# Splitting 192 channels as 128 + 64 instead of 96 + 96 in the projections of an attention block, with queries and keys made in one step

### What is the reference?

```python
h = tokens(x)                                     # (4, 256, 192), three gathered levels, fused
h = concatenate([cls_tok, h], axis=1)             # (4, 257, 192)
# attention, 8 heads of 24 channels
xn = _layernorm(h, axis=-1)
qkv = (xn @ w_qkv).reshape(B, N, 3, H, Dh).transpose(2, 0, 3, 1, 4)
q, k, v = (qkv[0], qkv[1], qkv[2])
attn = jnp.einsum('bhqd,bhkd->bhqk', q, k) * scale
attn = jax.nn.softmax(attn, axis=-1)
out = jnp.einsum('bhqk,bhkd->bhqd', attn, v)
h = h + (out.transpose(0, 2, 1, 3).reshape(B, N, C) @ w_proj + b_proj)
# feed-forward: each token goes to the expert of its highest router score
route = softmax(_layernorm(h) @ router_w + router_b)
h = h + max_prob * (silu(xe @ w1[e]) * (xe @ w2[e]) @ w3[e])
```

### Which lines change?

Each part of the channels is now 128 + 64 (channels 0 to 127 and 128 to 191). The 64 rows of the second part lie in SBUF twice, on partitions 0 to 63 and 64 to 127; for the turned tokens a further matmul against the identity makes the second copy. The queries and keys of a group are made in one step: first the two 64-row remainders, one on rows 0 to 63 and one on rows 64 to 127, into two banks, then the two products over 128 rows. The values of an image's two halves are made in the same way. In the plan each `k` moves one step earlier, beside its `q`, and from image 2 on the two `v` of an image stand in the earlier of their two steps. The small products of the class token and of the weights follow the new split; some of them write to another bank.

```diff
@@ -150,12 +149,12 @@
         lw0, lb_sb = wfx[:, 3 * C:3 * C + L0], wfx[:, 3 * C + L0:3 * C + L0 + 3]
         lb0_rep = sb("lb0_rep", [EMB, B * N2])
         bf_sb = sb("bf_sb", [1, C])
-        wqk_sb = sb("wqk_sb", [KH, 2, 2, G, P])
-        wvx_sb = sb("wvx_sb", [KH, 2, CX])
+        wqk_sb = sb("wqk_sb", [P, 3, G, P])
+        wvx_sb = sb("wvx_sb", [P, 2, CX])
         wqt_sb = sb("wqt_sb", [P, G, C])
         wproj_sb = sb("wproj_sb", [P, G, CE])
-        wpt_sb = sb("wpt_sb", [KH, 2, G, P])
-        rw_sb = sb("rw_sb", [KH, 2, E])
+        wpt_sb = sb("wpt_sb", [P, 2, G, P])
+        rw_sb = sb("rw_sb", [P, 2, E])
         rb_sb = sb("rb_sb", [P, E])
         wup_sb = sb("wup_sb", [P, E * 3 * HID])
         w3_sb = sb("w3_sb", [P, E * HC * C])
...
@@ -341,23 +340,22 @@
         scored = [(0, 1), (2, 3)] + [(s + 2,) for s in range(2, STEPS - 2)] + [(), ()]
         exped = [(), ()] + [((s - 2) ^ 1,) for s in range(2, STEPS - 2)] + [(12, 13), (14, 15)]
 
+        PART = (P, REST)
+        REST_OF = [slice(0, REST), slice(REST, P)]
+
         FIRST = [("xt", 0), ("xt", 1), ("q", 0), ("k", 0), ("xt", 2), ("xt", 3), ("q", 1), ("k", 1)]
         PLAN = [[] for _ in range(STEPS)]
-        PLAN[0] += [("q", 2), ("v", 0), ("v", 1)]
-        PLAN[1] += [("k", 2), ("nt", 0)]
-        PLAN[1] += [("xt", 4), ("xt", 5)]
-        PLAN[2] += [("q", 3), ("nt", 1)]
-        PLAN[2] += [("xt", 6), ("xt", 7)]
-        PLAN[3] += [("k", 3), ("v", 2), ("v", 3)]
+        PLAN[0] += [("q", 2), ("k", 2), ("v", 0), ("v", 1)]
+        PLAN[1] += [("nt", 0), ("xt", 4), ("xt", 5)]
+        PLAN[2] += [("q", 3), ("k", 3), ("nt", 1), ("xt", 6), ("xt", 7)]
+        PLAN[3] += [("v", 2), ("v", 3)]
         for n in range(2, GROUPS):
-            PLAN[2 * n] += [("q", n + 2)] * (n + 2 < GROUPS) + [("nt", n)] * (n + 1 < GROUPS)
-            PLAN[2 * n + 1] += [("k", n + 2)] * (n + 2 < GROUPS)
+            PLAN[2 * n] += [("q", n + 2), ("k", n + 2)] * (n + 2 < GROUPS) + [("nt", n)] * (n + 1 < GROUPS)
         for b in range(B):
             late = b + 1 == B
             PLAN[4 * b + 1 - late] += [("cs", b)]
             if b >= 2:
-                PLAN[4 * b - 1 - 2] += [("v", 2 * b)]
-                PLAN[4 * b - 1 - 1] += [("v", 2 * b + 1)]
+                PLAN[4 * b - 1 - 2] += [("v", 2 * b), ("v", 2 * b + 1)]
             PLAN[4 * b + 3] += [("ct", b)] * (not late)
         for n in range(GROUPS - 2):
             PLAN[min(2 * n + 4, n + 9)] += [("pv", n)]
...
@@ -425,14 +423,12 @@
             sp.dma_start(idx_sb[:, :], idx).then_inc(idx_in, 16)
             sp.dma_start(table.rearrange("p c n -> p (c n)"), runs0).then_inc(table_in, 16)
             sp.dma_start(wfx[:, :], wft).then_inc(wft_in, 16)
-            sp.dma_start(wvx_sb[:, :, 0:C], wv.rearrange("(p t) n -> p t n", t=2)).then_inc(wqkv_in, 16)
-            sp.dma_start(wqk_sb[:, :, :, :, :].rearrange("p t w g m -> p t (w g m)"),
-                         wqk.rearrange("(p t) n -> p t n", t=2)).then_inc(wqkv_in, 16)
+            sp.dma_start(wvx_sb[:, :, 0:C], wv.rearrange("p (t n) -> p t n", t=2)).then_inc(wqkv_in, 16)
+            sp.dma_start(wqk_sb[:, :, :, :].rearrange("p w g m -> p (w g m)"), wqk).then_inc(wqkv_in, 16)
             sp.dma_start(lwt_sb[:, :, :].rearrange("p g e -> p (g e)"), lwt).then_inc(lwt_in, 16)
             sp.dma_start(wqt_sb[:, :, :], wqt).then_inc(wqkv_in, 16)
-            sp.dma_start(wpt_sb[:, :, :, :].rearrange("p t g m -> p t (g m)"),
-                         wpt.rearrange("(p t) n -> p t n", t=2)).then_inc(rout_w_in, 16)
-            sp.dma_start(rw_sb[:, :, :], rw.rearrange("(p t) n -> p t n", t=2)).then_inc(rout_w_in, 16)
+            sp.dma_start(wpt_sb[:, :, :, :].rearrange("p t g m -> p (t g m)"), wpt).then_inc(rout_w_in, 16)
+            sp.dma_start(rw_sb[:, :, :].rearrange("p t e -> p (t e)"), rw).then_inc(rout_w_in, 16)
             sp.dma_start(rb_sb[:, :], rb.broadcast_to([P, E])).then_inc(rout_w_in, 16)
             sp.dma_start(wproj_sb[:, :, 0:C], wproj).then_inc(attn_w_in, 16)
             sp.dma_start(tok_l[L0:P, :, :, :].rearrange("p b h n -> p (b h n)"), interp2).then_inc(int2_in, 16)
...
@@ -693,8 +689,9 @@
             pe.wait_ge(k_in, 16)
             pe.wait_ge(clsn, 1)
             pe.wait_ge(run_hot_ready, 2)
-            for t in range(2):
-                last = pe.transpose(bank[5][0:KH, t * B:(t + 1) * B], xn1c[:, t:C:2], ident[0:B, 0:B])
+            pe.transpose(bank[5][:, 0:B], xn1c[:, 0:P], ident[0:B, 0:B])
+            pe.transpose(bank[5][0:REST, B:2 * B], xn1c[:, P:C], ident[0:B, 0:B])
+            last = mm(bank[5][REST:P, B:2 * B], xn1c[:, P:C], ident[0:B, 0:B], True, True)
             last.then_inc(cls_t, 1)
 
             pick_runs(2)
...
@@ -707,21 +704,24 @@
             pe.wait_ge(cls_ev, 1)
             pe.wait_ge(prep, 5)
             for t in range(2):
-                mm(bank[6][:, 0:G * P], xcp[:, t, :], wv_pad[:, t, :, :].rearrange("p h d -> p (h d)"), t == 0, t == 1)
+                m = PART[t]
+                mm(bank[6][:, 0:G * P], xcp[0:m, t, :], wv_pad[0:m, t, :, :].rearrange("p h d -> p (h d)"), t == 0, t == 1)
             for i in range(2 * G):
-                for t in range(2):
-                    mm(bank[6][:, G * P + 2 * i:G * P + 2 * i + 2], wqk_sb[:, t, i // G, i % G, :],
-                       xt1[:, t, 0:2, N], t == 0, t == 1)
+                w, g = divmod(i, G)
+                out = bank[6 - w][:, G * P + 2 * g:G * P + 2 * g + 2]
+                mm(out, wqk_sb[:, w, g, :], xt1[:, 0, 0:2, N], True, False)
+                mm(out, wqk_sb[REST_OF[w], 2, g, :], xt1[REST_OF[w], 1, 0:2, N], False, True)
             pe.wait_ge(rout_w_in, 16 * 3)
             for t in range(2):
-                last = mm(bank[6][0:KH, 300:300 + E], k[0:KH, K_ONE:K_ONE + KH], rw_sb[:, t, :], t == 0, t == 1)
+                m = PART[t]
+                last = mm(bank[6][:, 300:300 + E], k[0:m, K_ONE:K_ONE + P], rw_sb[0:m, t, :], t == 0, t == 1)
             last.then_inc(vcls_mm, 1)
 
             pick_runs(4)
             pe.wait_ge(px2_ev, 1)
             pe.wait_ge(lwt_in, 16)
             for g in range(G2):
-                last = mm(bank[5][0:EMB, 0:B * N2], lwt_sb[:, G1 + g, :], px2t[:, :, g, :], g == 0, g == G2 - 1)
+                last = mm(bank[4][0:EMB, 0:B * N2], lwt_sb[:, G1 + g, :], px2t[:, :, g, :], g == 0, g == G2 - 1)
             last.then_inc(e2_mm, 1)
 
             pick_runs(5)
...
@@ -788,26 +789,33 @@
                     last = mm(dst, k[:, at:at + P], f1[:, b // 2, :], False, True)
                 last.then_inc(tok_mm, 1)
 
-            def queries_or_keys(kind, n, dst):
+            def queries_and_keys(n, of_k):
 
                 b, g = divmod(n, G)
+                out = (SPARE["q", n], of_k)
                 pe.wait_ge(xt1_ev, HALVES * (b + 1))
-                for t in range(2):
-                    last = mm(dst[:, 0:S], wqk_sb[:, t, 0 if kind == "q" else 1, g, :], xt1[:, t, b, :], t == 0, t == 1)
-                last.then_inc(q_mm if kind == "q" else k_mm, 1)
+                for w in range(2):
+                    mm(out[w][:, 0:S], wqk_sb[REST_OF[w], 2, g, :], xt1[REST_OF[w], 1, b, :], True, False)
+                for w, signal in ((0, q_mm), (1, k_mm)):
+                    mm(out[w][:, 0:S], wqk_sb[:, w, g, :], xt1[:, 0, b, :], False, True).then_inc(signal, 1)
 
             def turn_tokens(n, dst):
                 pe.wait_ge(xn1_ready, n + 1)
-                for t in range(2):
-                    last = pe.transpose(dst[0:KH, t * P:(t + 1) * P], xn1[:, n, t:C:2], ident)
+                pe.transpose(dst[:, 0:P], xn1[:, n, 0:P], ident)
+                pe.transpose(dst[0:REST, P:2 * P], xn1[:, n, P:C], ident)
+                last = mm(dst[REST:P, P:2 * P], xn1[:, n, P:C], ident, True, True)
                 last.then_inc(xt1_t, 1)
 
-            def values_of(n, dst):
+            def values_of(n, of_last):
                 b, half = divmod(n, HALVES)
+                if half == 0:
+                    return
+                out = (SPARE["v", n - 1], of_last)
                 pe.wait_ge(xt1_ev, n + 1)
-                for t in range(2):
-                    last = mm(dst[:, 0:CX], xt1[:, t, b, half * P:(half + 1) * P], wvx_sb[:, t, :], t == 0, t == 1)
-                last.then_inc(v_mm, 1)
+                for i in range(HALVES):
+                    mm(out[i][:, 0:CX], xt1[REST_OF[i], 1, b, i * P:(i + 1) * P], wvx_sb[REST_OF[i], 1, :], True, False)
+                for i in range(HALVES):
+                    mm(out[i][:, 0:CX], xt1[:, 0, b, i * P:(i + 1) * P], wvx_sb[:, 0, :], False, True).then_inc(v_mm, 1)
 
             def class_scores(b, dst):
 
...
@@ -949,8 +957,7 @@
 
             work = {
                 "xt": (turn_tokens, xt1_ev), "v": (values_of, v_ev),
-                "q": (lambda n, dst: queries_or_keys("q", n, dst), q_ev),
-                "k": (lambda n, dst: queries_or_keys("k", n, dst), k_ev),
```

(55 more changed lines are left out.)

### What did one profiled run look like?

The page is one execution under the profiler, slowest core; times in us unless marked ns, Lnnn a source line. Parts: engine busy times, 40 slices in busy tenths (PEclk is TensorE's granted clock), DMA queues, the critical chain, the costliest instruction groups (busy, mean ns, idle before and its releaser), DMA issues. The chain is left out here.

```text
span 184.8 us, 3505 instructions
## 1 busy us (share of the span) xinstructions
PE 168.1 (91%) x1204; PEld 115.0 (62%) x1204; DVE 104.5 (57%) x345; ACT 68.4 (37%) x188; POOL 53.0 (29%) x81
## 2 busy tenths in 40 slices
PE   7999999889979999999999999877899999999940
PEld 3989887687747857667656646642366666665430
DVE  6789535295566475665998887847133333332320
ACT  2140022326326645335364651541343344443320
POOL 5877776042110101101204132460022202222222
PEclk9999999999999999999999999999999999999995
DMA  5991001199999999999101000021222999000000
GB/s 182 261 229 22 5 6 5 32 296 270 258 262 277 201 364 409 407 410 397 63 4 45 0 22 25 9 80 36 57 63 55 331 390 386 18 21 21 21 22 15
DMA packets 17951, 27.61 MB, mean 149 GB/s; under 512 B 2235, under 2 KB 13997, under 8 KB 17930
## 3 DMA queue, kind: packets, MB, share of 16 engines
q1 hardware_dynamic: 16114, 24.58, 43.4%
q0 software_dynamic: 1632, 2.07, 4.2%
q10 hardware_dynamic: 184, 0.69, 1.0%
HBM read 18.41 MB, written 9.11 MB: 149 GB/s over the span
## 5 line engine op out<-in xcount | busy, mean ns | idle before, releaser
L648 PE MATMUL psum<-wup_sb,area 64*128 64x512 f32 (+1 forms) x64 | 24.3, 629 | 1.4 <-ACT area L1103 1.4
L1454 DVE TENSOR_REDUCE nmax<-psum 128x2 f32<-128x512 f32 x32 | 20.4, 684 | 8.7 <-PE psum L648 8.7
L631 POOL DMA_INDIRECT out<-area,y_row x10 | 9.9, 990 | 47.4 <-DVE area L1675 33.2
L516 POOL DMA_INDIRECT area<-pix,idx_sb x22 | 21.3, 967 | 7.3 <-issue 6.0
L1186 ACT ACTIVATE area<-psum 128x512 f32<-128x512 f32 x32 | 17.2, 597 | 16.6 <-PE psum L648 16.6
L648 PE MATMUL psum<-heads,wqk_sb 96*128 96x257 f32 (+1 forms) x80 | 19.5, 371 | 0.7 <-ACT heads L1103 0.5
L648 PE MATMUL psum<-heads 32*128 32x256 f32 x256 | 18.5, 399 | 1.6 <-DVE nmax L1454 1.6
L1103 ACT ACTIVATE area<-psum 128x256 f32<-128x256 f32 (+6 forms) x27 | 13.1, 488 | 15.0 <-PE psum L1013 5.9
L1666 DVE TENSOR_TENSOR area<-area,psum 128x512 f32<-128x512 f32 x10 | 6.9, 688 | 20.2 <-ACT area L1265 19.2
L648 PE MATMUL psum<-w_sb,wup_sb 128*128 128x192 f32 x80 | 17.2, 367 | 0.0
L648 PEld LDWEIGHTS psum<-heads,wqk_sb 96*128 96x128 f32 x80 | 12.9, 189 | 6.1 <-issue 4.0
(11 more groups left out here) (191 smaller groups left out, 271.3 us busy)
## 6 DMA issues: line engine op xcount, KB each, us to landing
routed_rows<-empty SPq DMA_DIRECT2D x8, 882.0 KB, 13.3
wup_sb<-wup SPq DMA_DIRECT2D x8, 768.0 KB, 14.1
w_sb<-w SPq DMA_DIRECT2D x8, 384.0 KB, 15.4
heads<-wup SPq DMA_DIRECT2D x4, 768.0 KB, 5.2
heads<-w SPq DMA_DIRECT2D x4, 384.0 KB, 5.7
area<-routed_rows SPq DMA_DIRECT2D x7, 98.0 KB, 1.9
k<-consts ACTq DMA_DIRECT2D x1, 660.5 KB, 4.1
wqk_sb<-wqk SPq DMA_DIRECT2D x1, 384.0 KB, 6.7
```

The costliest lines, as they stand in the source:

```text
L516: pool.indirect_dma_start(out=dst, out_offset=None, in_=src, in_offset=bass.IndirectOffsetOnAxis(ap=idx_sb[:, col:col + 1].bitcast(U32), a ...
L631: pool.indirect_dma_start(out=out, out_offset=bass.IndirectOffsetOnAxis(ap=y_row[:, i:i + 1].bitcast(U32), axis=0), in_=y[:, i, :], in_off ...
L648: return pe.matmul(dst, lhs, rhs, start=first, stop=last)
L1454: dve.tensor_reduce(nmax[:, head // HG % 2, :, head % HG], S_BANK[head][:, :].rearrange("p (i n) -> p i n", i=HALVES), AX_X, ALU.max, nega ...
```

### How fast was the old version?

| what | value |
|---|---|
| time, median of 3 runs | 189.5 us (186.73, 190.41, 189.5) |
| the profiled execution: own time / span | 186.98 us / 184.8 us |
| busy over the span: TensorE, its weight loads, VectorE, ScalarE, GpSimd | 168.1, 115.0, 104.5, 68.4, 53.0 us |
| 43.0 to 62.3 us (attention steps 0 to 3 and what leads to them): TensorE, VectorE, ScalarE busy | 17.57, 10.70, 10.63 us of 19.3 |
| 62.3 to 78.0 us (steps 4 to 7) | 15.39, 10.29, 7.46 us of 15.7 |
| 78.0 to 95.0 us (steps 8 to 11) | 16.73, 12.53, 7.87 us of 17.0 |
| 126 to 184 us (the experts) | 49.91, 18.25, 18.99 us of 58.0 |
| granted TensorE clock | 1.00 in all these stretches up to 126 us, 0.97 from there |

### What was expected?

It took TensorE as busy nearly all the time in attention, with several steps ending on VectorE. Its terms summed to 0.8 us saved, and it forecast 188.5 us, no change that counts, range 186.0 to 190.7 us.

### Did it help?

The kernel now needs 4.2% more time.

The change made the kernel slower: 198.48 us median of 4 runs (193.9 to 203.4) against 188.37 us for the kernel before. The ratio, from the runs that a low clock held back least (193.9 and 195.8 us of the change), is 1.042, 95% interval 1.034 to 1.049. The forecast was 188.5 us and no difference. The profiled execution took 193.9 us with a span of 191.8 us, 7.0 us more than before.

A forecast was written before the change was run, and what follows sets the result against it.

The forecast's parts named there:

- sum of small gains and losses: Whole kernel: attention steps and the first two groups ahead of step 0 together give 0.8 us; within 2%: 0.79.
- Eight instructions become four and two pairs, 0.5 us less for a group.: Queries and keys: about 0.5 us less for each of 8 groups; values: 0.3 us less for each of four pairs.
- The third product of a turned tile costs 0.15 us.: Turned tokens: a third product for each of eight tiles adds 0.15 us a tile, 1.2 us.
- the stage ahead of step 0: First two groups, ahead of step 0: 0.9 us less, with 0.6 us added for the turned tokens.
- Steps 7 and 11 end on VectorE, so taking the keys out buys nothing.: Attention: steps 7 and 11 already end on VectorE, where scores wait for the maxima; moving keys out gains nothing.
- The sum over the steps: Attention: 0 and 1 unchanged; 2 and 3 give 0.3 us; 4/5 and 8/9 lose 0.1; 6/7 and 10/11 give 0.2.
- strongest way to the slower side: Attention: odd steps stay at VectorE's length, even ones grow, three tasks wait for ring banks ScalarE empties late; about 191 us.

### Why was the prediction wrong?

It forecast 188.5 us and no difference, as the sum of small gains and losses (0.8 us off the 189.5 us of before; that makes 188.7, not 188.5, which changes nothing). The change took 198.5 us by its median, and its ratio was 1.042 (interval 1.034 to 1.049).

**The main cause: each change of TensorE's array shape costs time, and the split 128 + 64 is full of them.** In blocks added to the kernel before, the same 16 instructions with 257 columns took 5.01 us with 128 and 64 rows in turn and 3.83 us when grouped, 0.20 us for each change. With 2 columns, the change's own block of 16 instructions took 2.49 us with eight changes, where 16 of one shape make 1.79 us: 0.09 us each. Products over 96 rows need no change beside those over 128 (a 128-row instruction behind a 96-row one started 0.11 us on, like any other), so the kernel before had no such changes inside a product. With the split alone, old plan and nothing made together, the kernel took 200.65 us, ratio 1.065; 3.4 us of its profiled execution are a stretch at half clock, but also at full clock its stages up to step 14 were 9.6 us longer than before, against 5.4 us with the whole change. The Trainium skill, on the page "TensorEngine Tiling (Array Packing)", section "Key Properties", says that changing the tiling mode drains TensorE; the traces agree that a change costs time, and 0.20 and 0.09 us are what it came to here. Ahead of step 0 this is most of what the change added: 2.2 us in the small products and, with 0.29 us in each of four turned tiles, 1.2 us there. The second cause is the new plan, 1.8 us in the attention steps.

Step by step:

- **"Eight instructions become four and two pairs, 0.5 us less for a group."** That pairs of 64 rows run together was right: 16 such instructions took 1.94 us, half of 16 one after the other. But around each pair the shape changes. Queries and keys of a group went from 1.83 to 1.60 us, 0.23 us less, not 0.5; the values of an image from 1.57 to 1.52 us, not 0.3 less. The split by itself raised queries and keys to 2.42 us, so most of what running together gives back is a cost that the split had made.
- **"The third product of a turned tile costs 0.15 us."** It cost 0.5 us: a tile takes TensorE 0.73 us and, with its two transposes alone, 0.22. Of that, 0.22 us is the product itself and 0.29 us the changes of shape around it, as it writes 64 columns: the same three products with full shapes took 0.44 us. With this the stage ahead of step 0 became 1.1 us longer, where the sum had 0.3 us less.
- **No term for the small products ahead of the attention.** The sum began at the first turned tokens. Their start moved by 2.5 us (40.38 to 42.91), the largest single item; 0.3 us of it stood already ahead of the first changed product. The eight class-token products alone went from 1.71 to 2.49 us with as many instructions. TensorE was busy there nearly without a break, so more work on it moved everything behind.
- **"Steps 7 and 11 end on VectorE, so taking the keys out buys nothing."** This was right: they are 3.22 and 3.48 us long, before 3.22 and 3.41 us, and TensorE's wait before the scores of step 8 grew from 0.35 to 1.56 us. The old products with the new plan made the steps an estimated 1.9 us longer at full clock. With all products of the change but queries and keys together in the odd step, the steps were back at 59.53 us (59.50 before), so the 1.8 us that they lost are the plan's.
- **The sum over the steps.** It gave 0.5 us less for steps 0 to 11; they took 1.8 us more. Steps 2 and 3 were to give 0.3 us and took 0.2 more; 4 and 5, 6 and 7, and 10 and 11 came within 0.2 us of the forecast. Steps 0 and 1 were to change nothing, as both ended on VectorE, and took 0.5 us more: with the keys step 0 grew by 0.4 us and TensorE's wait of 0.33 us before step 1 was gone. Steps 8 and 9 were to lose 0.1 us together and lost 1.0: step 8 grew by 0.6 us as forecast, but step 9 grew by 0.4 us where the sum had 0.5 us less, as a projection then waited 0.65 us for ScalarE.
- **The clock.** The forecast took it as given. In the profiled execution, 3.4 us of the first experts ran at half clock, 1.6 us of the 7.0. The change's four runs took 193.9, 195.8, 201.15 and 203.4 us at a granted clock of 0.981, 0.973, 0.945 and 0.930. Between the first and the last that is about 21 us more at half clock (2 x 0.070 x 201.2 less 2 x 0.019 x 191.8), worth up to 10.4 us, and they differ by 9.5 us: most of what the median has over 193.9 us is clock. Where in those runs the clock fell is not on record. The emptied steps have a share in it: four kernels with the new plan were profiled (the change, the plan alone, the change with one transpose for both copies, the change with its small products grouped), each with waits of 1.4 to 1.6 us before steps 8 and 12. In three of them the clock fell to half at both places, between 0.2 us before the end of the wait and 1.4 us after it, for 3.4 us or more. In the change itself it did not fall there. In the kernel before, with the split alone and with the pair in the odd step, where the longest wait was 1.38 us, it stayed full through steps 0 to 14. So such a wait often brings half clock and does not force it. It is not the only way there: half clock also came with TensorE busy, from 20 to 37 us with the pair in the odd step, from 18.1 to 25.0 us with the split alone, and from 44.5 to 58.2 us in the added blocks.

Together, at full clock: 2.5 us ahead of the turned tokens (2.2 of it in the changed small products), 1.1 us ahead of step 0, 1.8 us in the steps, 5.4 us; with 1.6 us of clock, the 7.0 us of the two profiled executions. The forecast's strongest way to the slower side, 191 us, named the odd steps but none of the array changes.

### What carries over to other kernels?

A remainder of 64 rows paired on the two halves of the array halves its time, but each passage between whole-array products and half-array ones costs nearly as much as one 257-column instruction (0.20 against 0.22 us; with 2 columns 0.09 against 0.11); count the passages first, and group products of one shape. For products of a few columns, where nothing is saved by fewer rows, a split into 96 + 96 that never leaves the whole array is better than 128 + 64 (1.71 against 2.49 us for the same 16 instructions). Where a copy is made by a plain product that writes 64 columns, let it be a transpose over 128 columns: a tile then took TensorE 0.22 us in place of 0.73, though the stage as a whole gained only 0.2 us, as TensorE then waited for ScalarE. And before moving work into another step, see which engine ends the step that it leaves: freed time of an engine that waits there is lost, while the step that takes the work grows.

### What did the runs show of the hardware?

- A change of shape falls on the two instructions behind it: with 257 columns they start 0.31 and 0.32 us after the one ahead, against 0.22 us in one shape; with 2 columns 0.18 and 0.13 us against 0.11.
- 64-row instructions on the two halves of the array start 6 ns apart and run together: 16 in 1.94 us.
- A transpose that writes only the lower 64 columns does not break a row of 128-column ones (eight in 1.07 us either way), while a plain product that writes 64 columns does, on the upper half (0.29 us for the two changes around it) and on the lower (the two behind it started 0.31 and 0.27 us on, in place of 0.22 and 0.16).
- With 2 columns an instruction on 96 rows takes 0.112 us (1.79/16), half of the 0.217 us of one with 257 columns, so few columns save little.
- The granted clock fell to half (1.2 GHz) at six of eight waits of 1.4 to 1.6 us in attention, and also in stretches where TensorE was never idle (20 to 37 us in the kernel with the pair in the odd step, where small products stand between products of 192 columns).
